# Moved norms, a split exponential and a new matmul order in a dilated attention and feed-forward kernel

### What is the reference?

```
def dilated_mask(seq_len):
    seg = pos // 64
    local = seg[None, :] == seg[:, None]
    diff = abs(pos[None, :] - pos[:, None])
    dil = (diff > 0) & (diff % 4 == 0) & (diff <= 4 * 64)
    return where(local | dil, 0.0, -inf)
def attn(h):                                  # no bias
    q, k, v = (h @ w_q), (h @ w_k), (h @ w_v)      # 16 heads of 64
    attn = softmax(q @ k.T * 64**-0.5 + dilated_mask(512))
    return (attn @ v) @ w_o
def ffn(h):
    return h @ W.T + b + h @ (up_aux @ lora_up @ lora_down @ down_aux).T
x = x + layernorm(attn(layernorm(x)))
x = x + layernorm(ffn(layernorm(x)))
```

### What does the change do?

- The lags of all stages after the input's grow by three steps (projection 8 instead of 5), while load and statistics stay at step 0 of a batch, the norm comes at 3 instead of 2, the transposes at 7 instead of 4, and the `xv` split at lag 8 (`LAG_XV`) instead of step 5. Relative to the projection, statistics and norm are so three and two steps earlier, transposes and `xv` where they were.
- GpSimd's `add_odd` waits for the VectorE norm or cast of the same step.
- The exponential of a score tile is two instructions, 1,024 and 512 columns; the mask matmuls of the unit that reuses the tile wait for the first, the local ones for the second.
- TensorE: the local shift comes right after the second local turn, ahead of the last class matmuls, in steps without extra work; in the step of the input's transposes the second head is projected ahead of the local scores; in the feed-forward's step it is projected ahead of the end of the scores.
- ScalarE: the early part of the `p_hi` conversion is 1,024 columns and the late one 512, the reverse of before (except in the transposes' step); in the feed-forward's step the early part goes ahead of the `y_sb` copies; `xC_hi` is made right after `xT_hi`.
- VectorE: the `xv_hi` cast is ahead of statistics and norm within a step.

```diff
@@ -42,14 +42,14 @@
 PAIR = 2 * GROUPS
-LAG_Y, LAG_S, LAG_SHIFT, LAG_PV = 5, 6, 7, 9
-LAG_TAIL = 10
+LAG_XV, LAG_Y, LAG_S, LAG_SHIFT, LAG_PV = 8, 8, 9, 10, 12
+LAG_TAIL = 13
 LAST_LAG = LAG_TAIL + 6
 WARM_FIRST, WARM_SECOND = 11, 6
-G_LOAD, G_STATS, G_NORM, G_CLASS, G_XT, G_XV = 0, 0, 2, 3, 4, 5
+G_LOAD, G_STATS, G_NORM, G_CLASS, G_XT = 0, 0, 3, 4, 7
 class Pos:
@@ -466,13 +466,27 @@
                 p = Pos(i, s, LAG_SHIFT + 1)
                 if p.valid(TOTAL):
                     split_p(p)
+                px, pt = Pos(i, s, 0), [Pos(i, s, LAG_TAIL + n) for n in range(7)]
                 p = Pos(i, s, LAG_PV)
-                if p.g > 0 and p.valid(TOTAL) and PAIR * i + s < END:
-                    add_odd(p)
+                if p.valid(TOTAL) and PAIR * i + s < END:
+                    if px.g == G_NORM and px.valid(TOTAL):
+                        wait_batch(pool, xn_ready, px, 1, 1)
+                    if pt[1].g == GROUPS - 1 and pt[1].valid(TOTAL):
+                        wait_batch(pool, a_ln_ready, pt[1], 1, 1)
+                    if pt[3].g == GROUPS - 1 and pt[3].valid(TOTAL) and PAIR * i + s != END - 1:
+                        wait_batch(pool, hid_ready, pt[3], 1, 1)
+                    if pt[6].g == GROUPS - 1 and pt[6].valid(TOTAL):
+                        wait_batch(pool, f_ln_ready, pt[6], 1, 1)
+                    px = Pos(i, s, LAG_XV)
+                    if px.g == 0 and px.valid(TOTAL):
+                        wait_batch(pool, xv_hi_ready, px, 1, 1)
+                    if p.g > 0:
+                        add_odd(p)
                 p = Pos(i, s, 0)
                 if p.g == G_STATS and p.valid(TOTAL):
                     rsqrt(x_var, x_rstd, x_mv, x_stats_ready, x_var_ready, x_rstd_ready, p)
-                if p.g == G_XV and p.valid(TOTAL):
+                p = Pos(i, s, LAG_XV)
+                if p.g == 0 and p.valid(TOTAL):
                     wait_batch(pool, z_done, p, GROUPS, -GROUPS)
                     wait_batch(pool, xv_hi_ready, p, 1, 1)
@@ -563,7 +577,7 @@
             def scores_begin(p):
-                wait_step(pe, exp_ready, p, 1, -1)
+                wait_step(pe, exp_ready, p, 2, -3)
                 wait_step(pe, y_hi_ready, p, 1, 1)
                 for bank in range(2):
                     pe.matmul(score[p.s % 2][:, bank * 512:bank * 512 + 512], ident_b[:],
@@ -572,6 +586,10 @@
             def scores_middle(p):
                 class_scores(p, xC_lo, y_hi, True)
+
+            def scores_local(p):
+
+                wait_step(pe, exp_ready, p, 2, -2)
                 local_scores(p, xT_hi, y_hi, True, False)
             def scores_end(p):
@@ -672,19 +690,28 @@
                     project(py, 0)
                 if ps.valid(TOTAL):
                     scores_middle(ps)
+                if new and py.valid(TOTAL):
+                    bank_free(py, prev, 1)
+                    if 0 < PAIR * i + s - LAG_Y < 5:
+                        pe.wait_ge(lora_copied, PAIR * i + s - LAG_Y)
+                    project(py, 1)
+                if ps.valid(TOTAL):
+                    scores_local(ps)
                 if tail:
                     wait_batch(pe, hidT_ready, pf, 1, 1)
                     for r in range(DIL):
                         last = pe.matmul(work[0][:, r * P:(r + 1) * P], hidT[:, r, :], weffT[:], start=True, stop=True)
                     last.then_inc(ffn_done, 1)
-                if ps.valid(TOTAL):
+                if ps.valid(TOTAL) and not tail:
                     scores_end(ps)
-                if py.valid(TOTAL):
+                if py.valid(TOTAL) and not new:
                     bank_free(py, prev, 1)
                     if 0 < PAIR * i + s - LAG_Y < 5:
                         pe.wait_ge(lora_copied, PAIR * i + s - LAG_Y)
                     project(py, 1)
+                if ps.valid(TOTAL) and tail:
+                    scores_end(ps)
                 if new:
                     wait_batch(pe, xT_lo_ready, p, 1, 1)
@@ -711,10 +738,12 @@
                     shift_class(pm)
                 if pv.valid(TOTAL):
                     attend_local(pv, 1, first)
+                if pm.valid(TOTAL) and not (new or tail):
+                    shift_local(pm)
+                if pv.valid(TOTAL):
                     attend_class(pv, 1 - first, first)
-                if pm.valid(TOTAL):
-                    if new or tail:
-                        shift_class(pm)
+                if pm.valid(TOTAL) and (new or tail):
+                    shift_class(pm)
                     shift_local(pm)
                 if pv.valid(TOTAL):
                     if PAIR * i + s == LAG_PV:
...
@@ -862,6 +891,12 @@
         @block.scalar
         def _(act):
+            def split_local(ph, cut):
+
+                wait_step(act, exp_ready, ph, 2, 2)
+                wait_step(act, z_done, ph, 1, -3)
+                act.activation(p_hi[ph.s % 4][:, cut:SC], p32[ph.s % 2][:, cut:SC], ACT.Copy).then_inc(p_hi_ready, 1)
+
             def scale_odd(pv):
                 u = work[1][:].rearrange("q (r d) -> q r d", r=DIL)
@@ -876,7 +911,7 @@
             def split_p(p):
-                wait_step(act, exp_ready, p, 1, 1)
+                wait_step(act, exp_ready, p, 2, 2)
                 wait_step(act, z_done, p, 1, -3)
                 act.activation(p_hi[p.s % 4][:, 0:CLS], p32[p.s % 2][:, 0:CLS], ACT.Copy).then_inc(p_hi_ready, 1)
                 act.activation(p_hi[p.s % 4][:, CLS:SC], p32[p.s % 2][:, CLS:SC], ACT.Copy).then_inc(p_hi_ready, 1)
@@ -896,6 +931,8 @@
                     wait_batch(act, xT_done, p, 1, 1)
                     wait_batch(act, shifted, p, GROUPS, -GROUPS)
                     act.activation(xT_hi[p.par][:], work[0][:], ACT.Copy).then_inc(xT_hi_ready, 1)
+                    wait_batch(act, xT_hi_ready, p, 1, 1)
+                    act.activation(xC_hi[p.par][:], xT_hi[p.par][:].rearrange("d (j r) -> d r j", r=DIL), ACT.Copy).then_inc(xC_ready, 1)
                 pf = Pos(i, s, LAG_TAIL + 5)
                 turned_first = p.g == G_XT and p.valid(TOTAL) or pf.g == GROUPS - 1 and pf.valid(TOTAL)
                 if pf.g == GROUPS - 1 and pf.valid(TOTAL):
@@ -903,6 +940,10 @@
                     wait_batch(act, hidT_done, pf, 1, 1)
                     act.activation(hidT[:], work[0][:], ACT.Copy).then_inc(hidT_ready, 1)
+                cut = CLS if p.g == G_XT and p.valid(TOTAL) else 512
+                pf_tail = pf.g == GROUPS - 1 and pf.valid(TOTAL)
+                if pf_tail and ph.valid(TOTAL):
+                    split_local(ph, cut)
                 for n in range(HG):
                     if py.valid(TOTAL):
@@ -910,28 +951,21 @@
                         wait_step(act, y_done, py, HG, n + 1)
                         wait_step(act, y_lo_ready, py, 1, -1)
                         act.activation(y_sb[py.s % 2][:, h, :], work[h][:], ACT.Copy).then_inc(y_copied, 1)
-                    if n == 0 and ph.valid(TOTAL):
-
-                        wait_step(act, exp_ready, ph, 1, 1)
-                        wait_step(act, z_done, ph, 1, -3)
-                        act.activation(p_hi[ph.s % 4][:, CLS:SC], p32[ph.s % 2][:, CLS:SC], ACT.Copy).then_inc(p_hi_ready, 1)
+                    if n == 0 and ph.valid(TOTAL) and not pf_tail:
+                        split_local(ph, cut)
                 if py.valid(TOTAL):
                     wait_step(act, y_copied, py, HG, HG)
                     wait_step(act, shifted, py, 1, -3)
                     act.activation(y_hi[py.s % 4][:].rearrange("d h g r i -> d (h g r i)"), y_sb[py.s % 2][:].rearrange("d h n -> d (h n)"), ACT.Copy).then_inc(y_hi_ready, 1)
                 if ph.valid(TOTAL):
-                    act.activation(p_hi[ph.s % 4][:, 0:CLS], p32[ph.s % 2][:, 0:CLS], ACT.Copy).then_inc(p_hi_ready, 1)
+                    act.activation(p_hi[ph.s % 4][:, 0:cut], p32[ph.s % 2][:, 0:cut], ACT.Copy).then_inc(p_hi_ready, 1)
                 if PAIR * i + s == END:
                     act.wait_ge(off_ready, 1)
                     for r in range(DIL):
                         last = act.activation(hid[:, r, :], x_mid[:, r, :], ACT.Identity, bias=t_off[:, r:r + 1], scale=t_rstd[1][:, r:r + 1])
                     last.then_inc(hid_ready, 1)
-                if p.g == G_XT and p.valid(TOTAL):
-
-                    wait_batch(act, xT_hi_ready, p, 1, 1)
-                    act.activation(xC_hi[p.par][:], xT_hi[p.par][:].rearrange("d (j r) -> d r j", r=DIL), ACT.Copy).then_inc(xC_ready, 1)
                 if pv.valid(TOTAL):
                     for h in range(HG):
@@ -942,7 +976,8 @@
                     wait_step(act, shifted, pm, 1, 1)
                     wait_step(act, p_ready, pm, 1, -1)
-                    act.activation(p32[pm.s % 2][:], score[pm.s % 2][:], ACT.Exp, scale=exp_scale).then_inc(exp_ready, 1)
+                    for cols in (slice(0, CLS), slice(CLS, SC)):
```

(28 more changed lines are left out.)

### What does the profiler show before the change?

One profiled execution on the slowest core, in us unless ns is written; L12 is line 12 of the kernel. 1 busy time (PEld: TensorE's weight loads), 2 busy tenths in 40 slices (PEclk: granted clock), 3 DMA queues, 4 the chain that ended last, 5 costly groups with the idle time before them and its releaser, 6 DMA issues.

```text
span 645.7 us, 21735 instructions
## 1 busy us (share of the span) xinstructions
PE 595.6 (92%) x8694; PEld 450.5 (70%) x8694; DVE 538.5 (83%) x1612; ACT 487.9 (76%) x815; POOL 494.2 (77%) x296
## 2 busy tenths in 40 slices
PE   6588999999999999999999999999999999999871
PEld 5345777776777767776777767776777767777761
DVE  4366877889889988989889988999889988989676
ACT  1446888887788877887788877887888887888840
POOL 5325679787889778887889778887889787888832
PEclk9588999999999999999999999999999999999995
DMA  5000000000001100100001100100001100000000
GB/s 171 1 2 18 14 7 2 19 19 19 3 3 35 35 2 3 35 19 20 2 2 36 35 2 3 36 19 19 2 3 35 29 9 3 18 20 2 20 18 16
DMA packets 16392, 12.15 MB, mean 19 GB/s; under 512 B 4287, under 2 KB 13988, under 8 KB 16292
## 3 DMA queue, kind: packets, MB, share of 16 engines
q1 hardware_dynamic: 15824, 10.62, 5.6%
q10 hardware_dynamic: 468, 0.15, 0.1%
HBM read 6.44 MB, written 2.10 MB: 13 GB/s over the span
## 4 chain that ended last, share of the span: by engine, by line
PE 71%; DVE 11%; issue 8%; ACT 6%; POOL 2%; DMA 0%; ACTq 0%; DVEq 0%; POOLq 0%
PE work L625 16%; PE score L552 12%; PE work L599 10%; PE score L559 8%; PE work L616 7%; PE work L545 4%; PE score L569 4%; PE work L547 4%; PE work L546 3%; DVE blk_max L1065 2%; DVE turned L1060 2%; ACT y_sb L912 2%; DVE att L1052 1%; ACT p_hi L924 1%; PE work L679 1%
## 5 line engine op out<-in xcount | busy, mean ns | idle before, releaser
L450 POOL TENSOR_TENSOR p_lo<-p,p_hi 128x1536 f16<-128x1536 f32 x63 | 195.7, 3106 | 2.8 <-ACT p_hi L882 2.7
L464 POOL TENSOR_TENSOR y_lo<-y_sb,y_hi 128x1024 f16<-128x1024 f32 x64 | 136.6, 2134 | 71.9 <-ACT y_hi L922 71.9
L1060 DVE STREAM_TRANSPOSE turned<-score 128x1536 f32<-128x1536 f32 x64 | 112.9, 1765 | 22.9 <-PE score L559 22.9
L625 PE MATMUL work<-vo,z_sb 128*128 128x128 f32 x992 | 127.1, 281 | 2.8 <-ACT z_sb L940 2.8
L912 ACT ACTIVATE y_sb<-work 128x512 f32<-128x512 f32 x128 | 76.3, 596 | 69.7 <-PE work L547 66.9
L625 PEld LDWEIGHTS work<-vo,z_sb 128*128 128x128 f32 x992 | 115.4, 191 | 8.9 <-ACT z_sb L940 4.0
L1065 DVE TENSOR_REDUCE blk_max<-turned 128x48 f32<-128x1536 f32 x64 | 112.2, 1753 | 2.2
L945 ACT ACTIVATE p<-score,g_max 128x1536 f32<-128x1536 f32 x63 | 97.1, 1541 | 0.0
L874 ACT ACTIVATE u_sb<-work,rden 128x128 f32<-128x128 f32 x216 | 61.6, 368 | 33.8 <-DVE rden L1048 33.8
L444 POOL TENSOR_TENSOR att_odd<-att_odd,u_sb 128x512 f32<-128x512 f32 x54 | 72.8, 1348 | 8.2 <-ACT u_sb L874 8.2
L922 ACT ACTIVATE y_hi<-y_sb 128x1024 f16<-128x1024 f32 x64 | 67.7, 1057 | 2.0
(11 more groups left out here) (194 smaller groups left out, 1145.8 us busy)
## 6 DMA issues: line engine op xcount, KB each, us to landing
x_in<-_attn_hidden_states_dram SPq DMA_DIRECT2D x8, 256.0 KB, 3.1
xn<-xn SPq DMA_DIRECT2D x32, 64.0 KB, 2.2
x_res<-_attn_hidden_states_dram SPq DMA_DIRECT2D x8, 256.0 KB, 2.9
out_dram<-x_out SPq DMA_DIRECT2D x7, 256.0 KB, 2.5
y_lo<-shift SPq DMA_DIRECT2D x64, 2.0 KB, 1.7
wq_sb<-in_L_attn_w_q_dram SPq DMA_DIRECT2D x1, 512.0 KB, 4.1
wk_sb<-in_L_attn_w_k_dram SPq DMA_DIRECT2D x1, 512.0 KB, 6.2
wv_sb<-in_L_attn_w_v_dram SPq DMA_DIRECT2D x1, 512.0 KB, 7.2
```

The source lines that it names most:

```text
L450: pool.tensor_tensor(p_lo[p.s % 4][:], p32[p.s % 2][:], p_hi[p.s % 4][:], ALU.subtract).then_inc(p_ready, 1)
L464: pool.tensor_tensor(y_lo[p.s % 4][:].rearrange("d h g r i -> d (h g r i)"), y_sb[p.s % 2][:].rearrange("d h n -> d (h n)"), y_hi[p.s % 4] ...
L625: last = pe.matmul(to[h][:, r * P:(r + 1) * P], z_sb[p.s % 2][h][:, r * P:(r + 1) * P], vo[:, h * PAIRS_W + p.g, :], start=True, stop=True)
L1060: dve.transpose(turned[:], score[p.s % 2][:]).then_inc(turned_ready, 1)
```

### What were the times without the change?

| what | value |
|---|---|
| time, median of 3 runs | 646.79 us (646.58 to 646.85) |
| profiled execution, its own time | 647.44 us |
| its span | 645.7 us |
| TensorE matmuls (PE) | 595.6 us busy, 92% |
| TensorE weight loads (PEld) | 450.5 us busy, 70% |
| VectorE (DVE) | 538.5 us busy, 83% |
| GpSimd (POOL) | 494.2 us busy, 77% |
| ScalarE (ACT) | 487.9 us busy, 76% |
| mask matmuls (L569) of successive steps begin at | 281.96, 290.55, 299.14, 310.12, 318.72, 329.38 us |
| transposes of a new batch (L659, in the step from 299.14) | 0.66 us |
| transposes and matmuls of the feed-forward (L665, L679, in the step from 318.72) | 0.60 and 1.16 us |
| chain that ended last | PE 71%, DVE 11%, issue 8%, ACT 6%, POOL 2% |

### What did the forecast say?

TensorE was taken to set the pace mid-kernel; 1.6 of 2.0 us of waiting per batch would return, 11 us in all, with ordinary steps near 8.59 us and the start about 1 us longer: 635 us, range 627 to 643.

### Faster or slower?

New time over old: 0.9678, so faster.

The changed kernel takes 624.78 us, median of four runs (623.93 to 626.93); the kernel before took 646.68 us in the comparison with it, median of four too (643.49 to 646.85). The ratio is 0.9678 with a 95% interval of 0.965 to 0.9705: 3.2% faster.

What follows compares the result with a forecast made beforehand.

Steps and rivals of the forecast that it cites:

- 11 us back from waits: Mid-kernel transposing and feed-forward steps: 1.6 of 2.0 us of TensorE waiting per batch comes back, 11 us in all.
- hundredths of a microsecond in each ordinary step: Ordinary steps: stay near 8.59 us; the local shift's new place may save some hundredths.
- the start gets about 1 us longer: Start of the kernel: a cost of the change, about 1 us.
- The transposing step: Step transposing a new batch, 10.98 us: about 1.7 us waiting, 0.83 for VectorE's sum and 0.41 for ScalarE's z_sb copy.
- Contention: VectorE's input norm under GpSimd's att_odd: takes 2.04 us against a_ln's 1.10 for as many elements; att_odd goes behind the norms.
- The spread of the norms: VectorE: norms in different steps, with att_odd behind them, take about 2 us from that step; the 0.83 us wait should go.
- VectorE's fuller step with cast and statistics: VectorE: a cost, statistics joining the xv_hi cast (0.72 us) in one step.
- The forecast's way to lose: Some 60 ordinary steps: second exponential and late z_done put ScalarE on the path, 0.25 us each, 651 us; slower had chance 0.07.
- the later z_sb copy: Ordinary steps: its cost is paid for by the split exponential, letting mask matmuls start after 1,024 columns; steps stay near 8.59 us.
- The feed-forward's step: Feed-forward step, 10.66 us: about 0.3 us per batch is waiting; earlier second-head projection and new ScalarE order recover most.

### Why was the prediction right in direction and too small?

Forecast were 635 us (627 to 643), about 12 us less; measured were 624.78, about 22 less, below the range. The forecast was a sum: 11 us back from waits in the transposing and feed-forward steps, 1 us lost in a longer start, and hundredths of a microsecond in each ordinary step, some 2 us in all. The step that failed is "the start gets about 1 us longer": the stretch up to the first mask matmul did get 0.4 us longer, but the first eight steps got 5.9 us shorter. Two further terms were too small: the transposing and feed-forward steps gave 12.9 us, and ordinary steps 4.3.

**The cause.** The 22 us came from TensorE, which ran the same 8,694 matmuls with fewer gaps (10.9 us less idle) and in less busy time (11.2 us less): 11.5 us from the six later transposing steps, 5.9 from the first eight, 4.3 from ordinary steps, 1.4 from feed-forward steps. No part stands alone, and the one that the others need is the split exponential: with it in one piece again, and all else of the change kept, the kernel took 645.8 us, as long as before (ratio 0.9996, 0.9966 to 1.0026). The split does not shorten an ordinary step by itself (8.59 us with the split and the old place of the local shift, as before the change); it lets TensorE keep an order that delays the exponential by 0.42 us. With GpSimd's att_odd not held back the kernel took 638.8 us, with the local shift at its old place 631.8, with the old order in the transposing step on TensorE and ScalarE 631.9, and with the old lags 626.9.

**The transposing step: right, undersized.** The forecast saw about 1.7 us of waiting in it and two causes, VectorE late under contention with GpSimd and ScalarE's late z_sb copy, and expected most of it back. It went from 10.98 to 9.06 us, 1.92 back. The waiting was reckoned too small because the transposes' modelled busy time of 0.66 us was taken off, while the next matmuls start 0.49 us after the first of them. The runs divide the gain: with the old lags, holding att_odd behind the norms gave 0.97 us (10.35 to 9.38); with att_odd held, putting the norms in different steps gave 0.32 (9.38 to 9.06); 0.63 are left for the rest, the order on TensorE and ScalarE. With that order alone taken back the step is 0.84 longer, so the parts do not simply add.

**Contention: right.** The input norm took 2.04 us with att_odd beside it, and 1.32 where att_odd waits for it and only the end of another GpSimd instruction, p_lo, runs beside its first 0.48 us. The clearest row is a run with att_odd free and the norm at its new place: two GpSimd instructions ran beside it and it took 3.01 us. A norm is four instructions, and the loss is in single ones: in the step with 2.04 us one of them took 1.29 us and ended within 0.1 us after att_odd, the others took 0.33 each; in the step with 3.01 two took 1.30 and 1.29 and ended within 0.1 us after att_odd and after the sum of att. The Trainium skill, "GPSIMD Engine Reference", section "Specifications", says that GpSimd shares its SBUF interfaces with VectorE and that they contend with VectorE instructions in a two-port mode or with two SBUF inputs. The trace agrees that a norm slows down beside GpSimd; which mode it runs in, no row shows.

**The spread of the norms: overrated.** The forecast counted it and the contention as one. With the old lags and att_odd held, the kernel took 626.9 us, and a batch of eight steps 70.52 us against 70.35. Spread without the hold, a batch took 72.01 us, longer than the 71.89 with neither. VectorE's fuller step with cast and statistics, counted as a cost, did not show in the length of the steps that repeat. The kernels with the new lags and the split have two longer steps early on, of 9.03 to 9.04 and 9.19 to 9.31 us; in the second TensorE waits 0.52 us for GpSimd's p_lo in the changed kernel, and what makes that late was not tried.

**Ordinary steps: undersized.** "Some hundredths" for the local shift's new place were 0.12 us, 8.59 to 8.47. With the shift back and the split kept, the steps are 8.59 again. The forecast's way to lose, ScalarE on the path of each ordinary step at 0.25 us, did not come. Something like it comes without the split: with one exponential these steps last 8.90 us, 0.43 more than with two and 0.31 more than before the change, because the mask matmuls wait for ScalarE. The split paid for the later z_sb copy in full, as the forecast had it.

**The start: wrong in sign.** Added statistics on VectorE were seen; TensorE's waits for the exponential and its clock were not. Ahead of its third and fourth unit TensorE waited 1.43 and 2.12 us for a whole exponential before the change, and 0.87 and 1.13 for its first part after it. Before, the stretches behind ran partly at the lower of the two clock levels (granted 0.76 and 0.81 from 44 to 52 us, 0.57 from 56 to 60); after, at 1.00. The first eight steps took 64.5 us instead of 70.4; with one exponential they took 70.1. The Trainium skill, "TensorE: Matmul & The Clock Gate", section "What's actually happening", describes two levels, 1.2 GHz when idle and 2.4 when busy. The trace agrees on the levels: granted were 0.5 and 1.00 of full speed.

Most of the 5.9 us is clock. Within the first eight steps TensorE was granted the lower level for 11.9 us before and 2.1 after; at half speed 9.8 us more of it cost about 4.9 (an estimate, as if TensorE were busy throughout). Some of it lies in the first step (8.55 us before, 7.21 after), which holds no wait for an exponential: the clock rose in it at 35.8 us before and at 33.3 after, and in six near copies of the changed kernel anywhere from 32.3 to 36.0. A transposing step among the eight gave 0.89 us (9.95 to 9.06), for the same reasons as the later ones. What the clock gave varies between near copies. Three kernels with the split waited 0.87 to 1.00 us ahead of the third unit, had a stretch at 0.66 to 0.78 behind it all the same, spent 7.8 to 8.7 us at the lower level and took 66.3 to 67.6 us for the eight steps. Some 3 us of the gain can thus be there in one kernel and absent in its near copy, and no run told why. All six kernels with the split took 67.6 us or less, the two with one exponential 70.1 and 70.4.

**The feed-forward's step.** 0.3 us of waiting were seen in it and 0.19 came back, with 0.12 in any ordinary step; what its new order alone is worth was not tried, nor was the reversed cut of the p_hi conversion. In the kernel with the old lags and att_odd held, and in that with one exponential, this step took 10.27 to 10.28 us, 0.2 less than in the changed kernel, and no run told what holds it there.

### What carries over to other kernels?

Where two engines contend, order them by hand: a wait added on the engine with time to spare (GpSimd) was worth 14 us here, and 7.7 with the old lags (634.6 to 626.9), though each wait looks like a cost. When a reordering makes the engine that is full run closer, look at which release it delays on another engine, and cut that other instruction so that its first part frees what is needed first; here the order with the cut saves 0.12 us an ordinary step, and the order without it costs 0.31. Where a step repeats often (43 ordinary ones here) read the steps by the starts of one instruction, to the hundredth: 0.12 us 43 times is 5 us, and modelled ends of matmuls do not show it. Where a kernel's start is thin with work, compare the granted clock there before a gain is put down to the change: here up to 4.9 of 22 us hang on it.

### What did the runs show of the hardware?

- TensorE's same matmuls from the second local turn to the output projection take 1.57 us with the class matmuls (128x128 weights) ahead of the local shift (128x64 weights), and 1.48 with the local shift first, with no wait shown in either. The local shift starts 0.32 us after the last class matmuls, and 0.22 us after the local turn (64x64 outputs).
- Four norm instructions of VectorE took 1.10 us with no GpSimd instruction beside them, 1.20 and 1.32 with the last 0.35 and 0.48 us of one, 2.02 to 2.18 with the whole of att_odd (128x512), and 3.01 with two such instructions. In each of the last two cases one norm instruction for each GpSimd instruction stretched from 0.33 to about 1.3 us and ended within 0.1 us after it. GpSimd's hardly changed: 1.27 us behind the norm, 1.26 to 1.36 beside it.
- Two exponentials over 1,024 and 512 columns take 1.69 us together, one over 1,536 takes 1.54: the cut costs 0.15 us of ScalarE.
- After waits of about 1 us in a start that is already thin with work, the granted clock fell in some kernels and not in others. Its rise in the first step came anywhere between 32.3 and 36.0 us in the eight kernels.
